# Value products of two key tiles in a row, and one ring of four banks for row maxima and side products

### What does this kernel compute?

```python
q = (x @ Wq + bq).reshape(B, N, 16, 16)
k = (y @ Wk + bk).reshape(B, M, 16, 16)
v = (y @ Wv + bv).reshape(B, M, 16, 16)
scores = jnp.einsum('bnhd,bmhd->bhnm', q, k) * scale
attn = softmax(scores)
out = jnp.einsum('bhnm,bmhd->bnhd', attn, v).reshape(B, N, 256)
x = x + tanh(g_xattn) * (relu(out @ W1 + b1) @ W2 + b2)
# then LayerNorm, router logits, top 64 tokens of each of 16 experts,
# three dense layers per expert, scatter-add
```

### Which lines change?

Value products are issued for two key tiles together, after the scores of every second key tile. The row maxima get a fourth bank, and the MLP, router and transpose products take their turn in the same four banks: such a user takes the oldest bank, which comes back to the ring after three further turns. The side products lie at even key tiles of three steps instead of close together in one or two. A third buffer of probabilities lies in `split_own`, which also holds the last projections' split parts, so ScalarE waits for all of their stores before the first step. Router statistics and stores of the MLP's result move to fit. The diff, cut to its core:

```diff
-MLP_UNITS = [(6, "w1_0"), (7, "w1_1"), (8, "w1_2"), (9, "w1_3"), (11, "w2_0"), (12, "w2_1")]
-LN_UNITS = [(6, "tr0"), (7, "tr1"), (9, "lg")]
+UNITS_OF_STEP = [[(6, "w1_0"), (8, "w1_1"), (12, "w1_2")], [(2, "w1_3"), (4, "w2_0"), (6, "w2_1")],
+                 [(2, "tr0"), (4, "tr1"), (6, "lg")], []]
+STATS_AT = [5, 7]
...
+ARING, AFTER_UNIT = 4, 3
+def row_max_ring():
+    ahead = (QT + LEAD) * QCHUNKS
+    bank, before, last = {}, {}, {}
+    for c in range(ahead):
+        bank[c], before[c] = c % (ARING - 1), last.get(c % (ARING - 1))
+        last[bank[c]] = c
+    turn, back = [ARING - 1] + [(ahead + i) % (ARING - 1) for i in range(ARING - 1)], []
+    last[ARING - 1] = ("neg", 0)
+    bank[("neg", 0)] = ARING - 1
+    def take(user):
+        turn.extend(b for b, left in back if left == 0)
+        back[:] = [(b, left - 1) for b, left in back if left]
+        b = turn.pop(0)
+        bank[user], before[user], last[b] = b, last[b], user
+        if isinstance(user, int):
+            turn.append(b)
+        else:
+            back.append((b, AFTER_UNIT))
+    for n in range(STEPS):
+        for kt in range(KT):
+            for h in range(HG):
+                if ahead < STEPS * ACH:
+                    take(ahead)
+                    ahead += 1
+            for at, name in plan(n):
+                if at == kt:
+                    take((name, n + 1 if name == "neg" else n // NG - 1))
+    return bank, before
...
+        prob_slots = [p_flat[:, 0:HG * QB], p_flat[:, HG * QB:2 * HG * QB],
+                      split_own[:, :, :].rearrange("p a n -> p (a n)")[:, 2 * QB:2 * QB + HG * QB]]
...
-        ps_a = pb("ps_a", [128, RING, 512], F32)
+        ps_a = pb("ps_a", [128, ARING, 512], F32)
-        ps_m = pb("ps_m", [128, 512], F32)
+        ps_m = ps_a[:, ARING - 1, :]
...
             for c in range(NPROJ - SPLIT_BUFS, NPROJ):
-                if c % SPLIT_BUFS not in (2, 3):
-                    act.wait_ge(stored[c], 16)
+                act.wait_ge(stored[c], 16)
...
-                        if h == 0 and s.n0 * KT + kt >= 2:
-                            wait(act, pv_done, s.count(KT, kt - 1))
+                        if h == 0 and s.n0 * KT + kt >= 3:
+                            wait(act, pv_done, s.count(KT, kt - 2))
...
+            def bank_turn(user):
+                before = A_BEFORE[user]
+                if isinstance(before, int):
+                    pe.wait_ge(a_free, before + 1)
+                elif before is not None:
+                    pe.wait_ge(spare_free, ORDER[before] + 1)
...
-                    if kt:
+                    if kt and kt % 2 == 0:
+                        times_v(s, kt - 2)
                         times_v(s, kt - 1)
-                    elif s.n0:
+                    elif kt == 0 and s.n0:
                         times_v(s.after(-1), KT - 1)
```

More of the change, by code:

```diff
@@ L72 @@
 SPREAD = 0.85
-BC_UNITS = [(0, "bc0"), (0, "bc1")]
-MLP_UNITS = [(6, "w1_0"), (7, "w1_1"), (8, "w1_2"), (9, "w1_3"), (11, "w2_0"), (12, "w2_1")]
-LN_UNITS = [(6, "tr0"), (7, "tr1"), (9, "lg")]
+BC_UNITS, MLP_UNITS, LN_UNITS = ["bc0", "bc1"], ["w1_0", "w1_1", "w1_2", "w1_3", "w2_0", "w2_1"], ["tr0", "tr1", "lg"]
+UNITS_OF_STEP = [[(6, "w1_0"), (8, "w1_1"), (12, "w1_2")], [(2, "w1_3"), (4, "w2_0"), (6, "w2_1")],
+                 [(2, "tr0"), (4, "tr1"), (6, "lg")], []]
+STATS_AT = [5, 7]
 NEG_AT = 10
@@ L108, in plan @@
     if n >= NG:
-        units += MLP_UNITS if n % NG == 0 else LN_UNITS if n % NG == 1 else []
+        units += UNITS_OF_STEP[n % NG]
     if n < STEPS - 1:
@@ L119, in spare_bank_order @@
         order += [("neg", n + 1) if u == "neg" else (u, n // NG - 1) for _, u in plan(n)]
-    order += [(u, NB - 1) for _, u in BC_UNITS + MLP_UNITS + LN_UNITS]
+    order += [(u, NB - 1) for u in BC_UNITS + MLP_UNITS + LN_UNITS]
     return {key: k for k, key in enumerate(order)}
 ORDER = spare_bank_order()
+ARING, AFTER_UNIT = 4, 3
[27 more added lines that the diff above has]
+    return bank, before
+A_BANK, A_BEFORE = row_max_ring()
 def expert_dmas(layer):
@@ L224, in flamingo @@
         p_flat = region[:, NG * GROUP_WORDS:NG * GROUP_WORDS + 2 * HG * QB]
-        probs = p_flat.rearrange("p (s h n) -> p s h n", s=2, h=HG)
         w_exp = region[:, :].rearrange("p (l e k o) -> p l e k o", l=3, e=EX, k=2)
@@ L276, in flamingo, with probs @@
         split_own = sb("split_own", [128, 2, 7 * QB // 2], F32)
+        prob_slots = [p_flat[:, 0:HG * QB], p_flat[:, HG * QB:2 * HG * QB],
+                      split_own[:, :, :].rearrange("p a n -> p (a n)")[:, 2 * QB:2 * QB + HG * QB]]
+        prob_slots = [slot.rearrange("p (h n) -> p h n", h=HG) for slot in prob_slots]
+        def probs(s, kt):
+            return prob_slots[(s.n0 * KT + kt) % len(prob_slots)]
         def three_parts(buf):
@@ L398, in bank, with neg_bank @@
         def bank(s, name):
-            return ps_m[:, :] if s.n0 < STEPS else tail_banks[int(name[-1]) if name != "lg" else 0]
+            if s.n0 == STEPS:
+                return tail_banks[int(name[-1]) if name != "lg" else 0]
+            return ps_a[:, A_BANK[(name, s.n0 // NG - 1)], :]
+        def neg_bank(s):
+            return ps_a[:, A_BANK[("neg", s.n0)], :]
         def score_bank(s, j):
@@ L568, in step @@
                 if s.n0 == STEPS - 2:
-                    sp.wait_ge(logit_stored, 16 * (NB - 1))
-                    sp.dma_start(chunk_logits, logit_scr.rearrange("e (c n) -> (e c) n", c=NC)
-                                 ).then_inc(chunk_in, 16)
                     load_experts(0, 2)
@@ L576, in step @@
                 prev = Step(s.n0 - NG, s.r)
-                if s.n0 > NG and s.g == 1:
+                if s.n0 > NG and s.g == 2:
                     store_x2(prev)
+                    store_xn2(prev)
                 if s.n0 + 2 < STEPS:
@@ L583, in step @@
                     spread_inverses(prev)
-                if s.n0 > NG and s.g == 1:
-                    store_xn2(prev)
-                    store_logits(prev)
                 if s.n0 + 1 < STEPS:
                     put_neg(s.after(1))
+                if s.n0 > NG and s.g == 2:
+                    store_logits(prev)
+                if s.n0 == STEPS - 2:
+                    sp.wait_ge(logit_stored, 16 * (NB - 1))
+                    sp.dma_start(chunk_logits, logit_scr.rearrange("e (c n) -> (e c) n", c=NC)
+                                 ).then_inc(chunk_in, 16)
             run_steps(sp, step)
@@ L783, in _ @@
             for c in range(NPROJ - SPLIT_BUFS, NPROJ):
-                if c % SPLIT_BUFS not in (2, 3):
-                    act.wait_ge(stored[c], 16)
+                act.wait_ge(stored[c], 16)
             act.wait_ge(mlp_in, 16 * LATE_LOADS)
             def unit(s, name):
+                if name == "neg":
+                    return
                 b = Step(s.n0 - NG, s.r)
@@ L834, in step @@
                         wait(act, scores_ready, s.count(TILES, j + 1))
-                        if h == 0 and s.n0 * KT + kt >= 2:
-                            wait(act, pv_done, s.count(KT, kt - 1))
-                        act.activation(probs[0:keys, (s.g * KT + kt) % 2, h, :], score_bank(s, j)[0:keys, :], ACT.Exp,
+                        if h == 0 and s.n0 * KT + kt >= 3:
+                            wait(act, pv_done, s.count(KT, kt - 2))
+                        act.activation(probs(s, kt)[0:keys, h, :], score_bank(s, j)[0:keys, :], ACT.Exp,
                                        scale=SCALE).then_inc(exp_done, 1)
@@ L847, in _ @@
             past = Step(STEPS)
-            for _, name in BC_UNITS + MLP_UNITS:
+            for name in BC_UNITS + MLP_UNITS:
                 unit(past, name)
             router_std(last)
-            for _, name in LN_UNITS:
+            for name in LN_UNITS:
                 unit(past, name)
@@ L937, in row_max @@
                 into = cmax[:, s.g % 2, :].rearrange("p (h t c) -> p h t c", h=HG, t=QT)
-                bank = ps_a[:, ring_bank(g_local, ACH), :]
+                bank = ps_a[:, A_BANK[s.count(ACH, g_local)], :]
                 if h < HG:
@@ L958, in neg_to_parts @@
                         wait(dve, neg_rows, s.count(NEG_DMAS))
-                    dve.tensor_copy(neg_parts[:, 0, :], ps_m[0:HG * QT, 0:128]).then_inc(neg_split, 1)
+                    dve.tensor_copy(neg_parts[:, 0, :], neg_bank(s)[0:HG * QT, 0:128]).then_inc(neg_split, 1)
                 if j == 1:
                     wait(dve, neg_split, s.count(3, 1))
-                    dve.tensor_tensor(out=neg_rest[:, :], in0=ps_m[0:HG * QT, 0:128], in1=neg_parts[:, 0, :],
+                    dve.tensor_tensor(out=neg_rest[:, :], in0=neg_bank(s)[0:HG * QT, 0:128], in1=neg_parts[:, 0, :],
                                       op=ALU.subtract).then_inc(spare_free, 1)
@@ L1025, in between @@
                     for half in range(2):
-                        if kt == half:
+                        if kt == STATS_AT[half]:
                             router_stats(prev, half)
```

(14 more changed lines are left out.)

### Where does the old version spend its time?

One profiled execution on the slowest core, in us unless ns is written; L12 is line 12 of the kernel. 1 busy time (PEld: TensorE's weight loads), 2 busy tenths in 40 slices (PEclk: granted clock), 3 DMA queues, 4 the chain that ended last, 5 costly groups with the idle time before them and its releaser, 6 DMA issues.

```text
span 859.8 us, 11831 instructions
## 1 busy us (share of the span) xinstructions
PE 775.2 (90%) x4322; PEld 284.3 (33%) x4322; DVE 619.1 (72%) x1211; ACT 512.6 (60%) x1025; POOL 109.0 (13%) x108
## 2 busy tenths in 40 slices
PE   7687899999999999999999999999999999964960
PEld 4433223223233433232334323323343222453430
DVE  3478888888886587888856888888567878347330
ACT  3434577777775477777755777777547779340210
POOL 0033600000001020000010200001011000431561
PEclk8989799999999999999999999999999999996995
DMA  7798301010110020100100200101010340490235
GB/s 203 159 279 171 92 1 27 1 26 2 26 26 27 2 74 3 26 23 4 41 12 4 73 9 20 27 1 52 1 49 26 92 155 11 150 352 19 49 34 104
DMA packets 46790, 52.72 MB, mean 61 GB/s; under 512 B 7711, under 2 KB 43152, under 8 KB 45953
## 3 DMA queue, kind: packets, MB, share of 16 engines
q1 hardware_dynamic: 44156, 46.72, 20.2%
q0 software_dynamic: 2576, 5.25, 3.3%
HBM read 35.25 MB, written 16.34 MB: 60 GB/s over the span
## 4 chain that ended last, share of the span: by engine, by line
PE 73%; DVE 10%; DMA 5%; ACT 5%; SPq 2%; issue 2%; POOL 1%; POOLq 0%; ACTq 0%; DVEq 0%
PE ps_v L1273 22%; PE ps_s L1296 19%; PE ps_a L1213 16%; DVE cmax L940 4%; PE ps_m L1251 3%; PE ps_m L1245 3%; PE ps_s L1392 3%; ACT region L837 3%; PE ps_s L1176 2%; PE ps_a L1217 1%; DMA q_scr<-cand_space 1%; DMA bqk<-in_bqk 1%; DVE xn_id L893 1%; PE ps_a L1374 1%; DVE finalists L1081 1%
## 5 line engine op out<-in xcount | busy, mean ns | idle before, releaser
L940 DVE TENSOR_REDUCE cmax<-ps_a 128x1 f32<-128x512 f32 x768 | 484.3, 682 | 114.7 <-PE ps_a L1213 114.6
L837 ACT ACTIVATE region<-ps_s 128x512 f32<-128x512 f32 (+1 forms) x807 | 420.7, 610 | 143.5 <-PE ps_s L1296 143.2
L1296 PE MATMUL ps_s<-region 99*128 99x512 bf16 (+1 forms) x807 | 306.3, 385 | 4.8 <-ACT region L837 3.7
L1213 PE MATMUL ps_a<-region 96*128 96x512 bf16 x768 | 294.2, 387 | 17.8 <-DMA region<-q_scr 10.2
L1273 PE MATMUL ps_v<-region 128*17 128x512 f32 (+1 forms) x1664 | 219.1, 598 | 0.7 <-ACT region L837 0.5
L1296 PEld LDWEIGHTS ps_s<-region 99*128 99x128 bf16 (+1 forms) x807 | 79.5, 99 | 228.6 <-ACT region L837 166.5
L1213 PEld LDWEIGHTS ps_a<-region 96*128 96x128 bf16 x768 | 76.0, 99 | 107.1 <-DVE cmax L940 47.3
L639 POOL TENSOR_TENSOR xn_t<-split_own,att_raw 128x512 f32<-128x512 f32 x6 | 7.5, 1276 | 390.4 <-DMA split_own<-inv_scr 390.4
L1273 PEld LDWEIGHTS ps_v<-region 128*17 128x17 f32 (+1 forms) x1664 | 27.6, 95 | 73.2 <-ACT region L837 69.0
L1164 PE MATMUL ps_s<-zeros 128*128 128x256 f32 x88 | 25.0, 446 | 15.3 <-DVE finalists L1081 14.1
L796 ACT ACTIVATE xn_t<-ps_m,b_sb 128x512 f32<-128x512 f32 x13 | 8.9, 687 | 37.0 <-PE ps_m L1245 37.0
(11 more groups left out here) (163 smaller groups left out, 466.2 us busy)
## 6 DMA issues: line engine op xcount, KB each, us to landing
region<-in_ew SPq DMA_DIRECT2D x10, 1024.0 KB, 11.9
region<-q_scr SPq DMA_DIRECT2D x16, 192.0 KB, 3.3
region<-k_scr SPq DMA_DIRECT2D x4, 600.4 KB, 7.2
x_in<-in_x SPq DMA_DIRECT2D x4, 512.0 KB, 8.6
region<-q_scr SPq DMA_DIRECT2D x16, 128.0 KB, 3.1
odd_sum<-zeros SPq DMA_DIRECT2D x1, 2048.0 KB, 10.5
att_raw<-pv_raw SPq DMA_DIRECT2D x64, 32.0 KB, 2.0
out<-x SPq DMA_DIRECT2D x4, 512.0 KB, 3.6
```

Source lines behind the costliest of these rows:

```text
L837: act.activation(probs[0:keys, (s.g * KT + kt) % 2, h, :], score_bank(s, j)[0:keys, :], ACT.Exp, scale=SCALE).then_inc(exp_done, 1)
L940: dve.reduce_max(into[:, h, t, c:c + 1], bank, AX.X).then_inc(a_free, 1)
L1213: last = pe.matmul(bank, q_rows[s.g][0:PARTS, h, cols], k_rows[s.g][0:PARTS, h, c * 512:(c + 1) * 512], start=True, stop=True)
L1296: pe.matmul(score_bank(s, j)[0:keys, :], k_rows[s.g][0:PARTS + 3, h, kt * 128:kt * 128 + keys], q_rows[s.g][0:PARTS + 3, h, :], start=True ...
```

### How fast was the old version?

| | before |
|---|---|
| time, median of 3 runs | 861.29 us (860.91 to 862.0) |
| the profiled execution | 861.65 us, its span 859.8 us |
| TensorE (PE) busy | 775.2 us (90% of the span) |
| VectorE (DVE) busy | 619.1 us (72%) |
| ScalarE (ACT) busy | 512.6 us (60%) |
| chain that ended last: TensorE | 73% of the span |
| ... value products, scores, maxima's products | 22%, 19%, 16% |
| TensorE busy from 160 to 196 us | 35.80 of 36.00 us, clock 1.00 |

### Faster or slower?

New time over old: 0.996, so close to no change.

The changed kernel took 857.12 us (median of 8 runs, 856.05 to 859.97) where the kernel before took 860.96 us beside it: a ratio of 0.996, 95% interval 0.9947 to 0.9972. It is faster by 3.8 us, under half of the 9 us that were forecast. The profiled execution has a span of 856.8 us.

A forecast was written before the change was run, and what follows sets the result against it. TensorE, nearly always busy, was taken to bound the sixteen attention steps. 861.3 - 15 (pairs) - 4 (ring's restart) + 6 (burst waits) + 2 (router statistics, evictions) + 2 (later start) = 852 us, range 841 to 861 us.

The forecast's parts named there:

- What a pair saves: Attention steps: two key tiles' value products in a row save 0.17 us a pair, 90 pairs, 15 us less.
- What the bursts cost: Longer bursts: 0.4 us wait a step where VectorE also splits negated maxima, 6 us; router statistics and MLP evictions, 2 us.
- The ring's restart: Ring of maxima no longer restarts at a step's end, about 0.28 us there; 15 steps give 4 us less.
- The last step: Last attention step has no maxima and goes at ScalarE's pace, so only 15 steps count for the pairs' saving.
- The later start: First exponential also waits for two stores out of split_own, the third probability buffer's place: 2 us later.
- The rival on the slower side: Bursts outrun VectorE's four banks and ScalarE's three by 0.3 us every pair: 27 us, ending near 868 us; slower 0.12.

### Why the prediction had the direction and missed the size

The main cause of the measured outcome: issuing value products in pairs shortened TensorE's own work by 20.9 us, and 16.2 us of that came back as waits (spacings of its products over the usual ones) in the longer bursts between the pairs, eight scores and products for the maxima in a row instead of four: waits for VectorE (9.7 us more ahead of the products for the maxima) and for ScalarE (7.3 us more ahead of scores). A later start (2.1 us) and a later early top-k (3.3 us in the tail) took more, and the new ring of banks and places of the side products gave 3.6 us back. Returning to value products after every key tile cost only 7.0 us (864.12 against 857.12 us), though it put all 20.9 us back: its waits in steps 1 to 15 were 15.2 us instead of 31.4 us. In a step without side products (those of the MLP and the router) pairs saved 0.67 us (36.17 against 36.84 us); in the nine steps that have side products, which VectorE and ScalarE serve too, or that make the last maxima, they saved next to nothing (385.2 against 385.4 us in all).

- **What a pair saves: right in kind, too small.** The forecast was 0.17 us for each of 90 pairs, 15 us. The second group of value products started 0.87 us after the first, against 0.99 us from a group to a score, and one entry of 0.09 us (from the last maximum's product to the group) went: 0.22 us for each of 96 pairs. The price of leaving a group had been an estimate, 0.08 us, and is 0.12 us. The Trainium skill, "TensorEngine Tiling (Array Packing)", Key Properties, says that changing the tiling mode drains TensorE, while tiles work independently; the trace fits this, since a second group of the heads' products, each in a quarter of the array, starts 0.87 us after the first, and a full-width product behind a group 0.10 to 0.12 us later than that.
- **What the bursts cost: the step that failed.** The prediction priced 6 us for VectorE's extra work and 2 us for router statistics and evictions in bursts, 8 us, where the bursts cost 16.2 us; less 4 us for the ring's restart, it had 4 us in all, where the waits rose by 12.6 us, from 18.8 to 31.4 us. VectorE was foreseen nearly right, 8 us against 9.7 us: an ordinary burst of eight passes four banks without a wait, and the burst with the negated maxima lost 0.55 us where 0.4 us were forecast. ScalarE was named with its pace (0.49 us an exponential against 0.44 us a pair of products), and then nothing was put down for it. With four scores in a row its three score banks were enough. In the first burst of eight of a step, behind ScalarE's copy of the value products, the last four scores came 0.49 us apart, at ScalarE's pace; in steps with side products more bursts did; in the other bursts at most the last score did. Waits ahead of scores doubled, from 9.4 to 18.5 us. 4.3 us of the rise of all waits lie in the last two steps (from 3.3 to 7.5 us), where there are fewer maxima or none. When VectorE's reductions were halved, the pairs still added 12.6 us of waits, 11.7 us of them ahead of scores.
- **The ring's restart: right.** The banks of the maxima's products were taken in turn, and the turn began anew in each step, which cost one product 0.29 us. With the shared ring and no pairs that wait was gone, waits ahead of the maxima's products fell from 8.2 to 2.3 us and all waits from 18.8 to 15.2 us; 4 us had been forecast.
- **The last step: right.** It has scores and no maxima, was forecast to go at ScalarE's pace and gain nothing, and took 26.8 us after 26.7 us (first score to the start of the last value product), though six pairs lie in it.
- **The later start: right.** Forecast 2 us. The first exponential's wait ended 2.05 us later. With the two stores waited for only where the third buffer is first written, the start was back and the kernel took 853.9 us; its trace puts only part of these 3.2 us at the start.
- **The tail: not in the sum.** The router products moved a step later, and the store of their logits went behind the DMA of the negated maxima in one queue. VectorE's early top-k, which picks candidates among the tokens of the first three blocks, waited 6.05 us for them. The value products ended 6 us earlier, but this chain on VectorE ended little earlier, and became what the tail waits for: TensorE stood for 3.19 us, and its clock was then at the lower level (0.50) for 3.3 us. The place in the queue did this and not the shorter attention alone: with value products after every key tile, which ended only 1.7 us earlier than before, the top-k began 4.4 us later than before and TensorE waited 3.60 us. With the two logits' DMAs in front, the kernel took 854.18 us and the tail was 123.2 us long, as before the change.
- **The rival on the slower side** had VectorE and ScalarE outrun by 0.3 us in every pair. Its price comes to 861.3 - 19 + 27 + 2 = 871 us and not to the 868 us given. Waits grew by 12.6 us over 90 pairs, 0.14 us each, so it came true by half. With only three banks for the maxima it came true in full: 896.83 us.

The Trainium skill, "TensorEngine Tiling (Array Packing)", PSUM Bottleneck, warns that tiling speeds TensorE up and not the emptying of its banks, which may then limit. The tiling is the same in both kernels; the runs agree as to the emptying, with 20.9 us of product time gained and 16.2 us given back, most of it in waits for the two engines that empty the banks.

That the total came out faster, as forecast, is partly luck: the pairs saved 5.9 us more than was put down for them, which hid over half of the missing price of the bursts.

What stays open: the two repairs (3.2 and 2.9 us less than the changed kernel) were not tried together, and neither was a fourth score bank, so ScalarE's share is read from the waits and not from a run that removes it. Why pairs gain next to nothing in the steps with side products, the bank that these take or the work that they bring, was not taken apart. One wait of 1.3 us for the negated maxima's DMA, at the start of one step of the changed kernel, came shorter or at another step in other runs, and its cause is not known.

### What carries over to other kernels?

When work on the bounding engine is gathered into groups, the work between the groups becomes a longer burst: price the burst for every engine that empties its results (pace against pace, from how many banks), not only for the slowest one. Price it for each kind of stretch as well: here the gain stayed where the engines had nothing else to do, and went where they had. Average busy shares of 71% (VectorE) and 59% (ScalarE) did not show that both engines would hold TensorE up. And when work is moved, follow each chain that ran beside it, here a top-k whose input went behind a waiting DMA in one queue: it can become what the end waits for. Where matmul records overlap, read waits from start-to-start spacings, since the list of waits shows only what is left after the overlap.

### What did the runs show of the hardware beyond the expected?

Halving the columns of VectorE's reduction from 512 to 256 took its mean from 680 to 420 ns. So 256 columns cost 260 ns, and about 160 ns of each (420 less 260) do not depend on the length; this is an estimate from two lengths. With it the waits ahead of scores grew by 4.0 us (18.5 to 22.5 us), and the place of it is the last score of a step, which takes a bank used only two scores before: it came 0.42 us late in each of 13 steps, where VectorE's waits had hidden it.

A wait of 3.19 us of TensorE behind the attention steps was followed by 3.3 us at the lower clock, 0.50 of full, and 16 products on zeros took 5.41 us there, against 3.72 us at the full clock. With value products after every key tile a wait of 3.60 us at the same place was followed by the lower clock too (0.50 from 741.6 to 744.8 us); with the two stores waited for later the wait was 1.45 us, and the 16 products took 3.72 us. No run tests more than this order of events.
